# Relative attention with one head in each row group, and side tasks placed in the bank of the turned probabilities

**Profiler page.** One profiled execution on the slowest core, in us unless ns is written; L12 is line 12 of the kernel. 1 busy time (PEld: TensorE's weight loads), 2 busy tenths in 40 slices (PEclk: granted clock), 3 DMA queues, 4 the chain that ended last, 5 costly groups with the idle time before them and its releaser, 6 DMA issues. The chain is left out here.

```text
span 4043.8 us, 100527 instructions
## 1 busy us (share of the span) xinstructions
PE 3498.1 (87%) x40568; PEld 2060.6 (51%) x40568; DVE 2289.3 (57%) x3850; ACT 1778.8 (44%) x3420; POOL 1516.1 (37%) x2567
## 2 busy tenths in 40 slices
PE   6998777979889799799889889978988988999889
PEld 3443654645545355355545546545654654555534
DVE  4334445747444576477477557747746755456533
ACT  2223222435324465366456446536645643455412
POOL 0000003607200477187277437708726750233200
PEclk8999778989979899999999989989999998799899
DMA  1110001001000111111011111111111100677422
GB/s 59 49 49 33 0 0 30 21 20 25 19 1 1 48 32 29 36 33 32 31 36 33 35 30 33 31 34 33 33 33 32 32 24 23 221 237 228 149 72 67
DMA packets 114579, 198.66 MB, mean 49 GB/s; under 512 B 20080, under 2 KB 77744, under 8 KB 110896
## 3 DMA queue, kind: packets, MB, share of 16 engines
q1 hardware_dynamic: 111184, 190.53, 15.8%
q10 hardware_dynamic: 2928, 1.61, 0.1%
HBM read 89.44 MB, written 51.51 MB: 35 GB/s over the span
## 5 line engine op out<-in xcount | busy, mean ns | idle before, releaser
L1075 PE MATMUL psum<-s_wqkv,s_hT 128*128 128x512 f32 x1344 | 716.8, 624 | 102.6 <-DVE s_hT L1365 88.4
L1318 POOL TENSOR_TENSOR s_cs<-s_cs,s_sn 128x512 f32<-128x512 f32 x448 | 569.2, 1272 | 267.9 <-DVE s_sn L1393 267.9
L1346 POOL TENSOR_TENSOR s_qn<-s_cs,s_rn 128x512 f32<-128x512 f32 x448 | 457.6, 1044 | 0.6
L1388 DVE TENSOR_TENSOR s_cs<-psum,s_tab 128x512 f32<-128x512 f32 x448 | 306.7, 685 | 67.7 <-issue 41.8
L1237 ACT ACTIVATE s_sq<-psum 128x512 f32<-128x512 f32 x448 | 267.5, 597 | 161.9 <-PE psum L1075 160.3
L1313 POOL MEMSET s_kT<- 128x256 f32 (+1 forms) x8 | 2.9, 365 | 836.0 <-POOLq L84 836.0
L1075 PEld LDWEIGHTS psum<-s_wqkv,s_hT 128*128 128x128 f32 x1344 | 215.8, 198 | 185.1 <-DVE s_hT L1365 95.3
L1114 PE MATMUL psum<-s_kT,s_qT 64*32 64x64 f32 (+1 forms) x13312 | 230.9, 232 | 86.2 <-issue 78.4
L1393 DVE TENSOR_TENSOR s_sn<-psum,s_tab 128x512 f32<-128x512 f32 x448 | 305.1, 681 | 0.0
L1398 DVE TENSOR_REDUCE s_ss<-s_sq 128x8 f32<-128x512 f32 x448 | 303.0, 676 | 0.0
L1272 ACT ACTIVATE s_va<-psum 64x256 f32<-64x256 f32 x768 | 288.7, 376 | 14.8 <-PE psum L1075 8.2
(11 more groups left out here) (369 smaller groups left out, 7254.3 us busy)
## 6 DMA issues: line engine op xcount, KB each, us to landing
rel_d<-s_raw SPq DMA_DIRECT2D x64, 768.0 KB, 4.0
s_vb<-s_va SPq DMA_DIRECT2D x576, 65.0 KB, 2.0
s_rel<-rel_d SPq DMA_DIRECT2D x64, 512.0 KB, 5.1
s_cb<-comb_d SPq DMA_DIRECT2D x18, 1024.0 KB, 6.3
s_wqkv<-in_l_wqkv SPq DMA_DIRECT2D x7, 1536.0 KB, 6.5
s_vb<-s_va SPq DMA_DIRECT2D x48, 130.0 KB, 2.3
s_vb<-s_va SPq DMA_DIRECT2D x192, 32.5 KB, 1.8
s_wo<-in_l_wo SPq DMA_DIRECT2D x7, 512.0 KB, 6.9
```

Of the source, the lines that this page charges most:

```text
L1075: pe.matmul(psum[:, bank, :], hT[:, b % 2, cols(t, P)], wqkv[:, cols(kind * G + g, BANK)], start=True, stop=True).then_inc(sem(name), 1)
L1318: pool.tensor_tensor(cs[:, kind, u % 3, :], cs[:, kind, u % 3, :], sn[:, kind, u % 2, :], ALU.add).then_inc(sem(name), 1)
L1346: pool.tensor_tensor(qn[:, kind, u % 2, :].rearrange("p (h d) -> p h d", h=8), cs[:, kind, u % 3, :].rearrange("p (h d) -> p h d", h=8), o ...
L1388: dve.tensor_tensor(cs[:, kind, u % 3, :].rearrange("p (h d) -> p h d", h=8), x, over(tab[:, t, 2 * kind, :], [0, 8], [1, DH]), ALU.mult)
```

**Timings so far.**

- time, median of 3 runs: 4052.71 us (4042.53 to 4068.53)
- profiled execution: its own time / its span: 4045.62 us / 4043.8 us
- stage of the relative attention: about 3425 to 3835 us of the span
- busy in 3550 to 3600 us: PE, DVE, ACT, POOL: 48.23, 30.06, 27.70, 17.03 of 50 us
- the same stretch: DMA share, moved, granted clock: 0.70, 227 GB/s, 1.00
- busy in 3440 to 3460 us: PE; DMA share; granted clock: 19.93 of 20 us; 0.65; 0.50
- POOL subtractions (one in each unit) in 3550 to 3600 us: 9, in 3600 to 3650 us 9, in 3650 to 3700 us 10
- PE idle ahead of the relative products, 3440 to 3840 us: 11.4 us
- mean of one: ACT copy of 384 columns; POOL subtraction; DVE addition of 128x1024: 491; 1893; 1225 ns
- mean of one DVE addition of 128x512 with a psum operand: 681 to 687 ns

**Computes.**

```python
def _L3_attn_ref(x, gamma, beta, Wq, Wk, Wv, Wr, u_bias, v_bias, Wo, bo, rel_pos_emb):
    ...
    q = heads(xn @ Wq)
    k = heads(xn @ Wk)
    v = heads(xn @ Wv)
    idx = jnp.arange(2 * L - 1) - (L - 1) + MAX_LEN
    r_emb = rel_pos_emb[idx]
    r = (r_emb @ Wr).reshape(2 * L - 1, NUM_HEADS, DEPTH).transpose(1, 0, 2)
    AC = jnp.einsum('bhld,bhmd->bhlm', q + u_bias[None, :, None, :], k)
    BD = jnp.einsum('bhld,hrd->bhlr', q + v_bias[None, :, None, :], r)
    score = (AC + _rel_shift(BD)) / jnp.sqrt(jnp.float32(DEPTH))
    attn = jax.nn.softmax(score, axis=-1)
    out = jnp.einsum('bhlm,bhmd->bhld', attn, v)
    out = out.transpose(0, 2, 1, 3).reshape(B, L, D_MODEL)
    return out @ Wo + bo
```

**Modification.** The stage gets a function of its own, without the causal branches. Four things differ in it.

- A unit is now the four heads of one quad, one in each row group. The scores go to four banks (256 columns in each) instead of two full ones; scores of two row groups are issued between relative products of the other two (`RAW_ORDER`).
- DVE adds in two halves of 128x512, each released by its own two scores; the maximum is taken last in the step. DVE copies relative product 1 at the start of its step instead of product 3 later. Relative products run 5 units ahead instead of 6, with 4 raw buffers instead of 3.
- Both sets of turned scores share one bank. From step 0 on all other tasks (queries, keys, values, turning back, turning out, output) use that bank too; the side banks hold relative products only. Before step 0, tasks go round six banks.
- The weighing of values goes over four column groups in turn instead of two.

```diff
-    SCORES, SIDE, TURN, WEIGHED, BACK = 0, 2, 4, 6, 7
-    AHEAD, RAW, REL, W3 = 6, 3, 8, 384
...
+    SCORES, SIDE, TURN, WEIGHED = 0, 4, 6, 7
+    AHEAD, RAW, REL, W3 = 5, 4, 8, 384
+
+    units = [(b, t, hq) for b in range(BATCH) for t in range(2) for hq in range(4)]
+    N, PER = len(units), len(units) // BATCH
+    last_of = {(b, t): PER * b + 4 * t + 3 for b in range(BATCH) for t in range(2)}
+    FIRST = -AHEAD - 2
+    XL, WL = 2, 3
+    RAW_ORDER = (2, 3, 0, 1)
+
+    side = {n: [] for n in range(FIRST, N + 8)}
+    for u in range(N):
+        side[u - AHEAD] += [("r", u, i) for i in range(4)]
     for b in range(BATCH):
...
+        side[b * PER - AHEAD - 2] += [("q", b, 0)]
+        side[b * PER - AHEAD - 1] += [("q", b, 1)]
+        side[b * PER - 4] += [("k", b, 0)]
+        side[b * PER - 3] += [("k", b, 1)]
+        side[b * PER - 2] += [("v", b, 0)]
         for t in range(2):
...
+            side[last_of[b, t] + WL + 1] += [("back", b, t)]
             side[last_of[b, t] + WL + 2] += [("turn", b, t)]
         side[last_of[b, 1] + WL + 3] += [("out", b, 0)]
-    order = [task for n in range(FIRST, N + 8) for task in side[n]]
+    order, bank_at, earlier, last_in = [], {}, {}, {}
+
+    def place(task, bank):
+        order.append(task)
+        bank_at[task], earlier[task], last_in[bank] = bank, last_in.get(bank), task
+
+    for n in range(FIRST, N + 8):
+        products = [task for task in side[n] if task[0] == "r"]
+        others = [task for task in side[n] if task[0] != "r"]
+        if n == 0:
+            last_early = [last_in[bank] for bank in range(SIDE)]
+        if n < 0:
+            for task in products + others:
+                place(task, len(order) % 6)
+            continue
+        for i in range(2):
+            for task in products[2 * i:2 * i + 2]:
+                place(task, SIDE + task[2] % 2)
+            if 0 <= n - XL < N:
+                place(("probs", n - XL, i), TURN)
+        for task in others:
+            place(task, TURN)
...
+    def on_vector(u):
+        return (1, 3) if u < AHEAD else (1,)
...
             def score(n, c, e):
-                b, t, rows, hqs, keys = units[n]
-                r = slice(ROW * (2 * rows + e), ROW * (2 * rows + e) + ROW)
...
+                b, t, hq = units[n]
+                row = ROW * (2 * c + e)
+                return pe.matmul(psum[:, SCORES + 2 * c + e, 0:LEN], qu[row:row + ROW, b % 2, hq, cols(t, P)],
+                                 kS[row:row + ROW, b % 2, hq, :], start=True, stop=True, skip_group_check=True)
+
+            def products(n, u, c):
+                s_on, r_on = 0 <= n < N, 0 <= u < N
+                if s_on:
+                    scores_free(n, c)
+                for e in range(2):
+                    if s_on:
+                        mm = score(n, c, e)
+                    if r_on:
+                        relative(u, 2 * c + e)
+                if s_on:
+                    mm.then_inc(sem("scores"), 1)
 
             def turn_probs(n, i):
                 pe.wait_ge(sem("centred"), n + 1)
-                if n >= 1:
-                    pe.wait_ge(sem("probs"), 2 * n - 1 + i)
+                bank_free(("probs", n, i))
                 for j in range(4):
-                    mm = pe.transpose(psum[:, TURN + i, cols(j, P)], sp[:, n % 3, i, cols(j, P)], ident[:, :])
+                    mm = pe.transpose(psum[:, TURN, cols(j, P)], sp[:, n % 3, i, cols(j, P)], ident[:, :])
                 mm.then_inc(sem("probs_turned"), 1)
...
-                blocks = keys // P
-                for c in range(4):
-                    i, s = divmod(c, blocks)
-                    for e in range(2):
-                        r = ROW * (2 * rows + e)
-                        head = 0 if causal else 4 * hqs[i] + 2 * rows + e
-                        mm = pe.matmul(psum[r:r + ROW, WEIGHED, cols(hqs[i], P)], vp[:, b % 2, s, head, :],
-                                       prT[:, n % 2, 4 * e + c, :], start=(s == 0), stop=(s == blocks - 1),
+                for s in range(2):
+                    for r in range(4):
+                        c, e = divmod(r, 2)
+                        mm = pe.matmul(psum[ROW * r:ROW * r + ROW, WEIGHED, cols(hq, P)], vp[:, b % 2, s, 4 * hq + r, :],
+                                       prT[:, n % 2, 4 * e + 2 * c + s, :], start=(s == 0), stop=(s == 1),
                                        skip_group_check=True)
                 mm.then_inc(sem("weighed"), 1)
...
             for n in range(FIRST, N + 8):
                 u = n + AHEAD
...
+                products(n, u, 0)
                 if 0 <= n - XL < N:
                     turn_probs(n - XL, 0)
-                if r_on:
-                    relative(u, 2)
-                    relative(u, 3)
+                products(n, u, 1)
                 if 0 <= n - XL < N:
                     turn_probs(n - XL, 1)
                 if 0 <= n - WL < N:
                     weigh(n - WL)
...
+            def add_relative(n, c):
+                dve.wait_ge(sem("scores"), 2 * n + c + 1)
...
+                dve.tensor_tensor(sp[:, n % 3, :, cols(c, LEN)], psum[:, SCORES + 2 * c:SCORES + 2 * c + 2, 0:LEN],
+                                  rel[:, n % REL, :, cols(c, LEN)], ALU.add).then_inc(sem("added"), 1)
+
+            def top(n):
+                dve.wait_ge(sem("added"), 2 * n + 2)
                 dve.tensor_reduce(mx[:, n % 3, 0:4], sp[:, n % 3, :, :].rearrange("p e (c k) -> p (e c) k", c=2),
                                   AX.X, ALU.max).then_inc(sem("max"), 1)
...
+                for i in on_vector(u) if 0 <= u < N else ():
+                    dst, at = keep_raw(dve, u, i)
+                    dve.tensor_copy(dst, at).then_inc(sem("raw_dve"), 1)
                 if 0 <= n < N:
...
+                    add_relative(n, 0)
+                    add_relative(n, 1)
                 for b in range(BATCH):
                     for t in range(2):
                         if n == last_of[b, t] + WL + 1:
                             normal(b, t)
-                if not causal and 0 <= u < N:
-                    dst, at = keep_raw(dve, u, 3)
-                    dve.tensor_copy(dst, at).then_inc(sem("raw_dve"), 1)
                 for kind, b, j in side[n]:
-                    if kind == "q" and not causal:
+                    if kind == "q":
                         query(b, j)
+                if 0 <= n < N:
+                    top(n)
```

More of the change, by code:

```diff
@@ L1830, in wide_attention @@
     scale = 1.0 / float(np.sqrt(DH))
-    src = core.xn if causal else core.h
-    SCORES, SIDE, TURN, WEIGHED, BACK = 0, 2, 4, 6, 7
-    AHEAD, RAW, REL, W3 = 6, 3, 8, 384
-    BF16 = mybir.dt.bfloat16
-    units = []
-    for b in range(BATCH):
-        for t in range(2):
[L1839 to L1862, removed]
+    src = core.h
@@ L1870, in wide_attention, with raw_count @@
+    def side_bank(task):
+        return bank_at[task]
+    def on_vector(u):
+        return (1, 3) if u < AHEAD else (1,)
+    def raw_count(u, j):
+        mine = j in on_vector(u)
+        return sum((i in on_vector(v)) == mine for v in range(u + 1) for i in range(4) if v < u or i <= j)
     with Stage(core) as st:
@@ L1875, in freed @@
             if kind == "r":
[L1876 to L1881, removed]
+                return sem("raw_dve" if j in on_vector(i) else "raw_act"), raw_count(i, j)
+            if kind == "probs":
+                return sem("probs"), 2 * i + j + 1
+            if kind == "back" or kind == "turn":
+                return sem({"back": "o", "turn": "oT"}[kind]), 2 * i + j + 1
+            if kind == "v" or kind == "out":
+                return sem({"v": "v_kept", "out": "done"}[kind]), i + 1
+            return sem(kind + "_kept"), 2 * i + j + 1
         qu = st.sb("qu", [P, 2, 4, LEN])
-        kS = st.sb("kS", [P, 2, 1 if causal else 4, LEN])
-        vp = st.sb("vp", [P, 2, 2, 1 if causal else H, ROW])
+        kS = st.sb("kS", [P, 2, 4, LEN])
+        vp = st.sb("vp", [P, 2, 2, H, ROW])
         sp = st.sb("sp", [P, 3, 2, BANK])
@@ L1892, in wide_attention @@
         oT = st.sb("oT", [P, 2, LEN])
[L1893 to L1911, removed]
+        wq = st.sb("wq", [P, H, ROW])
+        wk = st.sb("wk", [P, H, ROW])
+        w = core.c["l3_w"]
+        wr = st.sb("wr", [P, H, ROW])
+        rS = st.sb("rS", [P, 4, BANK])
+        qv = st.sb("qv", [P, 2, 4, LEN])
+        bias = st.sb("bias", [P, 4, 2])
+        raw = st.sb("raw", [P, RAW, 4, W3])
+        rel = st.sb("rel", [P, REL, 2, BANK])
         def tensor(pe):
@@ L1940, in key @@
                 bank_free(("k", b, i))
[L1941 to L1944, removed]
+                for j in range(2):
+                    mm = pe.matmul(psum[:, side_bank(("k", b, i)), cols(j, LEN)], wide_weights(wk, 2 * i + j),
+                                   src[:, cols(b, LEN)], start=True, stop=True)
                 mm.then_inc(sem("k_in"), 1)
@@ L1949, in value @@
                 for s in range(2):
```

(135 more changed lines are left out.)

84 lines of the change are left out of this document (16 added, 68 removed).

**Effect.** The kernel now needs 0.68% less time.

| | before | after |
|---|---|---|
| median | 4054.32 us (10 runs, 4042.53 to 4068.53) | 4028.85 us (10 runs, 4010.47 to 4048.64) |
| ratio after/before, 95% interval | | 0.9932 (0.991 to 0.9955) |
| profiled execution: time / span | 4045.62 / 4043.8 us | 4013.16 / 4011.3 us |
| first memset of the stage to first POOL subtraction | 3421.32 to 3468.28: 46.96 us | 3426.95 to 3452.93: 25.98 us |
| eight steps (one sequence), granted clock 1.00 throughout | 45.09 us | 43.33 us |

The account below looks back on a forecast made before the run. TensorE was taken to bound the stage; nearly all of its gain would go into waits, and 6 to 10 us be saved ahead of step 0. Sum: 10 to 20 us less than 4052.7, so 4037 us, 3995 to 4068 eight times in ten.

Parts of the forecast that it names:

- TensorE bounds this stage: In the stage before the change, TensorE is busy 48.23 of 50 us; DVE, ACT and DMA have room on average.
- 0.6 to 0.7 us of PE less in a unit: Bundles and weighing together save this much PE time per unit, at most 45 us over 64 units.
- The two bundles: Two scores and two relative products each, on four row groups: 0.9 us apiece, so 1.8 instead of 2.17 us.
- the weighing's gain: Weighing of values, 1.07 us over two column groups, should come to about 0.75 us.
- Nearly all of the gain goes into waits: In the eight steps, added waiting on the shared bank and DVE copies takes back nearly all the PE time saved.
- The one bank for turned probabilities and side tasks: A side task, one in nearly every step, finds the bank taken by exponentials for some 0.3 us.
- The late DVE copy of relative product 1: The copy follows the maximum on DVE; relative product 3 waits for it, about 1 us in four of eight steps.
- A unit takes about 5.3 us: Time of one unit in the kernel before, read from the window 3550 to 3600 us.
- hand walk: Walking eight steps of the changed kernel gave 5.2 to 5.4 us a unit.
- Ahead of step 0, 6 to 10 us: Before step 0, six banks and 5 instead of 6 units of lead, at granted clock 0.50, save this.
- 10 to 20 us less: The prediction's sum for the whole kernel, counted from 4052.7 us.
- The way to end slower: One bank makes PE, ACT and DVE take turns every step: unit 5.6 us or more, 4075 us; slower by over 1%: 0.10.

**Why the prediction was right in time, and which terms were mis-sized.**

**Outcome and main cause.** The change made the kernel 25 us faster by the medians (4054.3 to 4028.9 us), 28 us by the ratio of 0.9932. Two parts made it, in about equal shares. Six PSUM banks instead of two for the tasks ahead of step 0, put alone into the kernel before, brought 14 us (ratio 0.9965, 0.9946 to 0.9984). Everything else without it brought 15 us (ratio 0.9964, 0.9945 to 0.9983). Each interval is about 8 us wide to either side, so the times alone show only that the shares fit the whole; the traces are closer. Ahead of step 0 and between the first and the last subtraction together, the six banks alone took 20.7 us off the trace of the kernel before, all the rest alone 17.5 us, and the whole change 41.0 us.

The second share is that of the new unit with its four row groups. At clock 1.00 it shortens a sequence of eight steps from 45.1 to 43.3 us. In the trace with the new units alone the six sequences behind the first gave 9.0 us, the first gave 8.8 us, at a mean granted clock of 0.89 where before had 0.76, and the last steps took 2.6 us back. With scores and relative products of a bundle put back on the same two row groups, a sequence took 47.7 us at clock 1.00, and the kernel 4141.8 us.

**"TensorE bounds this stage": right.** Before, PE was busy 43.32 of the 45.09 us of a sequence.

**"0.6 to 0.7 us of PE less in a unit": right in sum, split otherwise.** The two bundles take 0.85 and 1.04 us, 1.89 together (forecast 1.8; before 2.17). The weighing gives 0.4 us where I forecast 0.3: unhindered, PE goes on after 0.57 us, before after 1.00. A step without side tasks and waits took 1.27 + 0.59 + 0.90 + 0.58 + 1.00 = 4.34 us before and takes 0.85 + 0.59 + 1.04 + 0.59 + 0.57 = 3.64 us now. Against that, the projections of queries and keys, now one pair a step, take 1.06 us each, where two together took 1.92 and 1.82 us; that is 0.5 us more in a sequence. So the work on PE fell by about 0.6 us a unit, 5 us a sequence. I had put the weighing's gain down to the order over four column groups. It is not the order: with two column groups at a time the weighing stayed as short (0.59 us) and the sequence too (43.33 us). What is left as the cause is two products for each column group instead of four; no run varied that alone.

The Trainium skill, "TensorE: Matmul & The Clock Gate" (Part 3, "The mechanism"), says that matmuls on different row groups overlap in the array, and this case's traces agree: 1.28 us for a bundle on two row groups, 0.85 to 1.04 us on four.

**"Nearly all of the gain goes into waits": right in kind, too strong, and only in part for the reasons given.** PE work of a sequence fell by about 5 us, its time by 1.8 us, so about 3 us, not nearly all, went into added waits. The prediction named two waits. Their sizes, and what it did not name:

- The one bank for turned probabilities and side tasks, with side tasks waiting for the exponential: 0.2 us a step (forecast 0.3), so 1.7 us in a sequence. With half of the exponential's work the sequence is 1.6 us shorter.
- The late DVE copy of relative product 1, behind the maximum: 0.7 us in three of eight steps, 2.1 us (forecast about 1 us in four). With half of the maximum's work the bundle falls from 1.73 to 1.19 us, and the sequence by 1.6 us. But the kernel before had a wait for a late DVE copy too, 0.8 us in two of eight steps, so only about 0.5 us of it was added.
- The one bank again, not named. Twice in a sequence two side tasks fall into one step, and the second waits until the first has been copied out: 0.4 and 0.7 us more. Once a sequence the first transposes wait until DVE has added the queries out of that bank: 0.7 us more.
- PE's wait for finished queries ahead of a relative product, not named either. Its bundle takes 2.40 us instead of 0.85; before, such a bundle took 2.94 us instead of 1.27. This wait is not one that the change added.

By these readings the one bank costs about 3.5 us in a sequence, as much as all of the added waiting. Only the part that waits for the exponential was tested by a run; a kernel whose side tasks have a bank of their own was not run.

The lines are of the kernel after. In the first and the last two, PE waits for the shared bank; the second is the wait for finished queries, in the bundle that began at 3544.76.

```profile
3540.02 0.63 PE L1994 MATMUL psum<-c_ident,s_sp 128*128 128x128 f32 x4 [0.61 <-DVE s_qu L2189]
...
3546.31 0.56 PE L1957 MATMUL psum<-s_rS,s_qv 32*128 32x384 f32 x1 [0.85 <-DVE s_qu L2189]
...
3555.93 1.13 PE L1940 MATMUL psum<-stream_h,s_wk 128*128 128x256 f32 x4 [0.37 <-ACT s_oT L2155]
...
3562.12 1.13 PE L1940 MATMUL psum<-stream_h,s_wk 128*128 128x256 f32 x4 [0.58 <-DVE stream_x L2220]
```

The same wait for queries in the kernel before:

```profile
3616.12 0.56 PE L1965 MATMUL psum<-s_rS,s_qv 32*128 32x384 f32 x1 [1.18 <-DVE s_qu L2235]
```

The Trainium skill, "TensorEngine Tiling (Array Packing)" (Performance Considerations, "PSUM Bottleneck"), warns that tiling speeds up TensorE and not the emptying of PSUM, so that the copies can become the limit. The trace agrees in part: PE's idle time in a sequence went from 1.77 to 3.46 us, but PE stayed the busiest engine, 39.87 of 43.33 us against DVE's 27.77.

**"A unit takes about 5.3 us", and 5.2 to 5.4 us after: the first number was mis-read.** I counted POOL subtractions in windows of 50 us. The distance between every eighth subtraction gives 5.64 us before and 5.42 us after. My hand walk for after came within 0.02 us of that; against the true number before it was a gain of 0.22 us a unit, 14 us over 64 units, not nearly none.

**"Ahead of step 0, 6 to 10 us": the term that was mis-sized most.** In the traces this stretch fell from 46.96 to 25.98 us. Six banks alone took it to 31.2 us on the kernel before, and two banks in the change put it back to 44.7 us. I had counted PE's own work and one unit less of lead. What I had not counted is that with two banks each product stands behind a copy, and that this went along with granted clock 0.50 (19.93 of 20 us busy, in the kernel before), where the change ran at 1.00 in the same stretch. In total time the head start is worth 14 us, above the 6 to 10 forecast, though the interval (6 to 22 us) reaches down to them. How much of it is the clock stays open.

**The sum, and what was luck.** The terms as I wrote them do not give "10 to 20 us less": 5.3 us a unit before and 5.2 to 5.4 after is between 6 us less and 6 us more over 64 units, and with 6 to 10 us ahead of step 0 the sum is anything from nothing to 16 us less. With the two terms put right, 14 and 14, it would have been 28 us. The forecast of 4037 us was 8 us above the 4028.85 measured, and it came that near partly by luck, as the sum was set higher than its terms. The range, 3995 to 4068 us, would have held an unchanged time too.

**The way to end slower did not come.** It was put at 5.6 us a unit or more. Measured against the mis-read 5.3 that was 0.3 us more than before, but before already took 5.64; the unit went down to 5.42. PE, ACT and DVE do take turns at the one bank, for some 3.5 us in a sequence.

**What to carry to other kernels.**

Find the period of a stage by the distance between equal events a whole period apart, not by counting events in a window. When products of small contraction are spread over more row groups, forecast the bundle by what its longest products take alone (here the pair of relative products took 0.90 us, and the bundles with scores added 0.85 to 1.04 us), and then walk the bank of each following product: the copy that frees it takes back part of the gain. Read the same walk from the trace before, as a wait that is already there is not added. Look for idle banks in the part of a stage where the pipeline fills; here using them was worth about as much as the rebuilt units (14 and 15 us, each give or take 8).

**What the runs showed of the hardware.**

The granted clock can stay at the lower of its two levels while the profile shows PE busy all the time. In the run with two row groups to a bundle PE was busy 20.00 of 20 us and 49.42 of 50 us at granted clock 0.50, that is 1.2 GHz, and ran the same kind of work later at 1.00, that is 2.4 GHz, busy 36.69 of 40 us. (Busy time includes waits inside joined groups of products, so it can overstate what PE did.) The clock of that run fell between 3440 and 3445 us and again between 3525 and 3530 us, and in these two stretches PE was busy 4.24 and 4.15 of 5 us. The Trainium skill, "TensorE: Matmul & The Clock Gate" (Part 1, the table of the two states), ties the lower level to an engine that was idle and the higher one to a busy engine; by the busy time of the profile this case's rows do not agree, and here the measurement decides.

Each of the four runs with that order was over 55 us slower than the slowest of the kernel before on that chip (4117.37 against 4059.47 us), so an order of products that overlaps less can also go with a lower clock. Why the clock fell there, and not in the kernel before, which also works with two row groups, no run here shows.
